# Four chained low-rank layers: where the identity comes from, which queue loads the weights, and where one small product stands in TensorE's order

## What was changed

The identity is no longer loaded: GpSimd writes column minus row into a tile, and VectorE compares it with zero. VectorE, not GpSimd, clears the tile that TensorE's warming matmuls read. The table for the folds (`m16`, `fold16`, `fold64`) is still loaded, at the end of SP's first list, and the three reductions out of it stand later in VectorE's list. All eight weight chunks are issued by SP, W1's chunk 0 first, then W2's four, then W1's other three; before, SP issued five and ScalarE's queue three. The index loads go from SP to GpSimd's queue, the coefficients and b1 from GpSimd's to SP's. In the loop, `low_turn(b-2)` stands behind the first 6 of the 12 matmuls of `second(b-2)`, where before it stood ahead of all 12.

```diff
--- before.py
+++ after.py
@@ -116,6 +116,8 @@
         xts = sb("xts", [P, 2 * P + 2])
         x2s = sb("x2s", [P, P])
         ss = sb("ss", [P, P])
+        row_col = x2s[:, :].bitcast(I32)
+        table = ss[:, :]
         bd23 = sb("bd23", [P, P])
         bdiag = sb("bdiag", [P, B])
         beta = sb("beta", [P, B])
...
@@ -293,15 +298,15 @@
                     return
                 sp.dma_start(out[b], out_sb[b % 2][:, :]).then_inc(out_sent[b % 2], 16)
 
-            sp.dma_start(ident, consts[:, 0:P]).then_inc(ident_in, 16)
-            load_w(2, w2, w2_raw, (0, 2))
-            load_w(1, w1, w1_raw, (1,))
-            for k, src in enumerate((idx1, idx2, idx3)):
-                sp.dma_start(idx_sb[0:1, k * B:(k + 1) * B], src.rearrange("(a n) -> a n", a=1)).then_inc(idx_in, 16)
-            load_w(1, w1, w1_raw, (2, 3))
+            load_w(1, w1, w1_raw, (0,))
+            load_w(2, w2, w2_raw, range(C))
+            load_w(1, w1, w1_raw, range(1, C))
+            sp.dma_start(coeff_sb[:, :], coeff.partition_broadcast(P)).then_inc(coeff_in, 16)
+            sp.dma_start(p1_in[:, :], b1).then_inc(p1_arrived, 16)
             for h, part in enumerate(HALVES):
                 sp.dma_start(w0t[:, part, :], w0.rearrange("(c p) n -> p c n", p=P)[:, part, :]).then_inc(w0_in[h], 16)
             load_x(0)
+            sp.dma_start(table, consts[:, 0:P]).then_inc(table_in, 16)
             sp.wait_ge(idx_in, 48)
             pick_2(0)
             pick_2(1)
@@ -360,17 +365,17 @@
                 nc.gpsimd.tensor_tensor(v_lo[b % 2][0:RANK, :], v_whole[b % 2][0:RANK, :],
                                         v_hi[b % 2][0:RANK, :].bitcast(F32), ALU.subtract).then_inc(v_lo_done, 1)
 
-            nc.gpsimd.memset(s_const[:, :], 0.0).then_inc(zeroed, 1)
+            nc.gpsimd.iota(row_col, [[1, P]], base=0, channel_multiplier=-1).then_inc(row_col_done, 1)
+            for k, src in enumerate((idx1, idx2, idx3)):
+                pool.dma_start(idx_sb[0:1, k * B:(k + 1) * B], src.rearrange("(a n) -> a n", a=1)).then_inc(idx_in, 16)
             nc.gpsimd.iota(lane[:, :], [[0, 1]], base=0, channel_multiplier=1).then_inc(lane_done, 1)
             nc.gpsimd.memset(s48[:, :], 0.0).then_inc(zeroed, 1)
             nc.gpsimd.memset(xts[:, 0:P], 0.0).then_inc(zeroed, 1)
-            pool.dma_start(p1_in[:, :], b1).then_inc(p1_arrived, 16)
-            pool.dma_start(coeff_sb[:, :], coeff.partition_broadcast(P)).then_inc(coeff_in, 16)
-            pool.wait_ge(zeroed, 3)
+            pool.wait_ge(zeroed, 2)
             for t in p1t:
                 for g in (1, 3):
                     nc.gpsimd.tensor_copy(t[:, :, g, :], xts[:, 0:P].rearrange("p (c r) -> p c r", c=C)).then_inc(zeroed, 1)
-            pool.wait_ge(ident_in, 16)
+            pool.wait_ge(ident_done, 1)
             for c in range(1, C):
                 pool.wait_ge(w_in[1][c], 16)
                 d = w1_raw[:, c, c * P:(c + 1) * P]
...
@@ -641,9 +646,9 @@
                 pe.matmul(t, lb[b % 2][:, :], v_lo[b % 2][:, cols], start=False, stop=True)\
                     .then_inc(o_ready, 1)
 
-            pe.wait_ge(zeroed, 1)
+            pe.wait_ge(blank, 1)
             keep_busy(7)
-            pe.wait_ge(ident_in, 16)
+            pe.wait_ge(ident_done, 1)
             g1_turn(0)
             keep_busy(3)
             fold(0)
@@ -687,8 +692,9 @@
                     first(b)
                 if b + 1 < B:
                     x_turn(b + 1)
+                second(b - 2, slice(0, 2))
                 low_turn(b - 2)
-                second(b - 2)
+                second(b - 2, slice(2, C))
                 ranks(b - 2)
                 y_turn(b)
                 low(b - 1)
@@ -802,9 +808,6 @@
                     act.wait_ge(out_sent[b % 2], 16 * (b // 2))
                 act.activation(out_sb[b % 2][:, :], ps_o[b % 2][:, :], ACT.Copy).then_inc(o_done[b % 2], 1)
 
-            act.dma_start(w1_raw[:, 0, :], w1[0:P, :]).then_inc(w_in[1][0], 16)
-            for c in (1, 3):
-                act.dma_start(w2_raw[:, c, :], w2[c * P:(c + 1) * P, :]).then_inc(w_in[2][c], 16)
             g1_round(0)
             for d in range(C):
                 w2_round(d)
...
@@ -983,11 +986,10 @@
                 dve.scalar_tensor_tensor(lw[b % 2][lows, :], ps_s[lows, b % 2 * S:(b % 2 + 1) * S], beta[lows, b:b + 1],
                                          lw[b % 2][lows, :].bitcast(F32), ALU.add, ALU.subtract).then_inc(l_done, 1)
 
-            dve.wait_ge(ident_in, 16)
-            dve.tensor_reduce(m16[:, :], ident.rearrange("p (b r) -> p b r", r=R2), AX.X, ALU.add).then_inc(fold_done, 1)
-            dve.tensor_reduce(fold16[:, :], ident.rearrange("p (b r) -> p r b", r=R2), AX.X, ALU.add)\
-               .then_inc(fold_done, 1)
-            dve.tensor_tensor(fold64[:, :], ident[:, 0:RANK], ident[:, RANK:P], ALU.add).then_inc(fold_done, 1)
+            dve.memset(s_const[:, :], 0.0).then_inc(blank, 1)
+            dve.wait_ge(row_col_done, 1)
+            dve.tensor_scalar(ident, row_col, 0, None, ALU.is_equal).then_inc(ident_done, 1)
+            dve.wait_ge(ident_done, 1)
             diagonal(1, 0, first_diag)
             diagonal(2, 0, diag_added[2])
             diagonal(2, 1, diag_added[2])
@@ -1002,8 +1004,14 @@
             turned_rest("g1", 2, g1t)
             dve.wait_ge(coeff_in, 16)
             dve.tensor_scalar(coeff2[:, :], coeff_sb[:, :], 2.0, None, ALU.mult).then_inc(coeff_ready, 1)
+            dve.wait_ge(table_in, 16)
+            dve.tensor_reduce(m16[:, :], table.rearrange("p (b r) -> p b r", r=R2), AX.X, ALU.add).then_inc(fold_done, 1)
+            dve.tensor_reduce(fold16[:, :], table.rearrange("p (b r) -> p r b", r=R2), AX.X, ALU.add)\
+               .then_inc(fold_done, 1)
+            dve.tensor_tensor(fold64[:, :], table[:, 0:RANK], table[:, RANK:P], ALU.add).then_inc(fold_done, 1)
             dve.wait_ge(fold_done, 3)
-            dve.wait_ge(zeroed, 7)
+            dve.wait_ge(blank, 1)
+            dve.wait_ge(zeroed, 6)
             dve.tensor_copy(s_const[:, R1:R1 + R2], fold16[:, :]).then_inc(scatter_done, 1)
             dve.tensor_copy(s_const[:, RANK + R1:RANK + R1 + R2], fold16[:, :]).then_inc(scatter_done, 1)
             dve.tensor_copy(s48[:, R1 + R2:RANK], fold16[:, :]).then_inc(scatter_done, 1)
```

More of the change, by code:

```diff
@@ L135, in lora_stack_kernel @@
         ps_s = ps("ps_s", [P, D])
-        ident_in = sem("ident_in")
+        table_in = sem("table_in")
         coeff_in = sem("coeff_in")
@@ L154, in lora_stack_kernel @@
         out_sent = [sem(f"out_sent{i}") for i in range(2)]
+        blank = sem("blank")
+        row_col_done = sem("row_col_done")
+        ident_done = sem("ident_done")
         zeroed = sem("zeroed")
@@ L486, in q1_sum @@
                 wait_taken(("p1", 0))
-                pe.wait_ge(zeroed, 7)
+                pe.wait_ge(zeroed, 6)
                 thrice(ps_s[:, :], [lambda d, t=t: t[:, d, :, :].rearrange("p g r -> p (g r)") for t in p1t],
@@ L857, in _ @@
             act.activation(xts[:, P:2 * P + 2], ps_s[:, R1:XR], ACT.Copy).then_inc(xts_done, 1)
-            act.wait_ge(zeroed, 7)
+            act.wait_ge(zeroed, 6)
             act.activation(xts[:, 0:P].rearrange("p (g r) -> p g r", r=R1)[:, 0::2, :],
```

## The program it belongs to

```python
# x: (8, 128, 512) f32, each of the 8 batches b with its own mask, coefficient and adapters
# layer 0: full product plus a masked sign product, weighted per batch
d0 = x @ W0.T + b0 + (x @ (2 * mask[b] - 1)) * coeff[b]
x  = x + d0
# layer 1: full product plus rank 32, A chosen per batch
x  = x + x @ W1.T + 0.5 * (x @ A1[i1[b]]) @ B1.T
# layer 2: full product plus rank 16, A and B chosen per batch
x  = x + x @ W2.T + b2 + 2.0 * (x @ A2[i2[b]]) @ B2[i2[b]].T
# layer 3: rank 16 alone
x  = x + (x @ B3[i3[b]].T) @ A3[i3[b]].T
```

## The kernel as it stood

| | |
|---|---|
| median of 3 runs | 108.88 us (108.72 to 109.54) |
| profiled execution: time, span | 108.84 us, 106.9 us |
| TensorE (PE) busy | 98.9 us (93%) |
| VectorE (DVE) busy | 70.9 us (66%) |
| ScalarE (ACT) busy | 56.0 us (52%) |
| GpSimd (POOL) busy | 47.4 us (44%) |
| chain that ended last | PE 56%, DVE 26%, DMA 7%, issue 5% |
| mean granted TensorE clock | 1.000 |

### Its profile

One profiled execution on the slowest core, in us unless ns is written; L12 is line 12 of the kernel. 1 busy time (PEld: TensorE's weight loads), 2 busy tenths in 40 slices (PEclk: granted clock), 3 DMA queues, 4 the chain that ended last, 5 costly groups with the idle time before them and its releaser, 6 DMA issues.

```text
span 106.9 us, 1798 instructions
## 1 busy us (share of the span) xinstructions
PE 98.9 (93%) x507; PEld 78.0 (73%) x507; DVE 70.9 (66%) x108; ACT 56.0 (52%) x117; POOL 47.4 (44%) x43
## 2 busy tenths in 40 slices
PE   6679999999999999999999999699499999999990
PEld 6555887887488874948874887588388788888980
DVE  0369474692599678653799999999999933403231
ACT  1273842666654664541940985923964964322430
POOL 7303950000030003640070599999999995040220
PEclk9999999999999999999999999999999999999999
DMA  0999999767456999328999994020220212102022
GB/s 16 388 224 374 391 279 311 115 184 245 85 104 129 363 244 317 133 45 281 334 395 344 393 337 179 6 49 0 98 49 0 98 49 97 31 25 98 0 94 103
DMA packets 19726, 18.73 MB, mean 175 GB/s; under 512 B 11030, under 2 KB 11414, under 8 KB 19718
## 3 DMA queue, kind: packets, MB, share of 16 engines
q1 hardware_dynamic: 19062, 17.38, 52.0%
q0 software_dynamic: 224, 0.47, 2.3%
q10 hardware_dynamic: 432, 0.79, 2.1%
HBM read 16.53 MB, written 2.10 MB: 174 GB/s over the span
## 4 chain that ended last, share of the span: by engine, by line
PE 56%; DVE 26%; DMA 7%; issue 5%; ACT 2%; SPq 1%; POOL 0%; DVEq 0%; ACTq 0%; POOLq 0%
DVE m_raw L934 13%; PE ps_a L565 10%; PE ps_o L626 9%; PE ps_t L424 7%; DVE w_raw L934 7%; DMA w_raw<-in_L_cond_W_dram 7%; PE ps_o L469 5%; PE ps_l L482 5%; PE ps_s L482 4%; PE ps_o L475 3%; DVE xs_lo L909 2%; PE ps_l L594 2%; DVE lw L983 1%; PE ps_a L626 1%; DVE x L960 1%
## 5 line engine op out<-in xcount | busy, mean ns | idle before, releaser
L934 DVE SCALAR_TENSOR_TENSOR m_raw<-m_raw,coeff,w0t 128x1024 f32<-128x1024 int32 x12 | 22.7, 1910 | 2.5 <-issue 2.2
L360 POOL TENSOR_TENSOR g1t_lo<-v_whole,g1t_lo 64x512 fp32r<-64x512 f32 x8 | 13.9, 1739 | 17.8 <-ACT g1t_lo L781 17.8
L626 PE MATMUL ps_o<-g_hi,g1t_hi 128*128 128x512 f32 (+1 forms) x64 | 19.4, 386 | 0.0
L565 PE MATMUL ps_a<-m_raw,xt 128*128 128x512 f32 x32 | 14.4, 592 | 0.0
L626 PEld LDWEIGHTS ps_o<-g_hi,g1t_hi 128*128 128x128 f32 x64 | 11.3, 189 | 1.7
L626 PE MATMUL ps_o<-g_lo,g1t_hi 128*128 128x512 f32 (+1 forms) x32 | 12.1, 379 | 0.0
L915 DVE TENSOR_TENSOR g1t_hi<-ps_t,g1t_hi 128x512 fp32r<-128x512 f32 x8 | 5.5, 690 | 7.3 <-ACT g1t_hi L745 7.2
L565 PEld LDWEIGHTS ps_a<-m_raw,xt 128*128 128x128 f32 x32 | 5.8, 190 | 5.7 <-issue 5.4
L352 POOL TENSOR_TENSOR w2t_lo<-w_raw,w2t_hi 128x1024 fp32r<-128x1024 f32 x2 | 5.8, 2911 | 4.4 <-ACT w2t_hi L737 4.4
L934 DVE SCALAR_TENSOR_TENSOR w_raw<-w_raw,coeff,w0t 128x1024 f32<-128x1024 int32 x4 | 7.6, 1942 | 0.0
L960 DVE SCALAR_TENSOR_TENSOR x<-ps_a,xsum,b_sb 128x512 f32<-128x512 f32 x8 | 6.0, 745 | 2.2 <-PE ps_a L579 1.6
(11 more groups left out here) (178 smaller groups left out, 230.7 us busy)
## 6 DMA issues: line engine op xcount, KB each, us to landing
m_raw<-in_mask_Bx4096x_ik_dram SPq DMA_DIRECT2D x12, 512.0 KB, 5.7
x_in<-in_x_dram SPq DMA_DIRECT2D x4, 512.0 KB, 5.8
w_raw<-in_mask_Bx4096x_ik_dram SPq DMA_DIRECT2D x4, 512.0 KB, 6.7
out_dram<-out_sb SPq DMA_DIRECT2D x7, 256.0 KB, 2.0
w_raw<-in_L_cond_W_dram SPq DMA_DIRECT2D x5, 256.0 KB, 6.5
w0t<-in_L_cond_W_dram SPq DMA_DIRECT2D x2, 512.0 KB, 8.1
w_raw<-in_L_cond_W_dram ACTq DMA_DIRECT2D x3, 256.0 KB, 4.9
a_in<-in_L_cond_lora_A_dram SPq DMA_DIRECT2D x8, 64.0 KB, 2.5
```

The costliest lines, as they stand in the source:

```text
L360: nc.gpsimd.tensor_tensor(v_lo[b % 2][0:RANK, :], v_whole[b % 2][0:RANK, :], v_hi[b % 2][0:RANK, :].bitcast(F32), ALU.subtract).then_inc(v ...
L565: last = pe.matmul(ps_a[b % 2][:, :], xt[b % 2][:, c, :], raw[SLOT[b]][:, c, :], start=(c == 0), stop=(c == C - 1))
L626: pe.matmul(t, xb[:, c, h, :], g12[g][:, c, cols], start=(c == 0 and h == 0 and g == 0), stop=False)
L934: dve.scalar_tensor_tensor(raw[SLOT[b]][:, part, :], raw[SLOT[b]][:, part, :].bitcast(I32), coeff2[:, b:b + 1], w0t[:, part, :], ALU.mult, ...
```

## A guess before measuring

The prediction took TensorE to bound the kernel from about 12 to 50 us, with VectorE's mask work setting when `z_add` comes in the loop. It summed 108.9 - 1.35 (start) - 0.8 (loop) = 106.7 us, range 105.3 to 108.3.

## Measured

The kernel now needs 1.5% less time.

The changed kernel takes 107.84 us (median of 20 runs, 106.74 to 109.78) against 109.27 us of the kernel before (20 runs, 108.72 to 109.72, taken beside it). The ratio is 0.9846, with a 95% interval of 0.9821 to 0.9870; it leaves out the changed kernel's six executions more than 1.5% above its fastest, all at a granted clock of 1.00, so where their slowness is the kernel's own, the ratio of the two medians, 0.987, is the fairer one. The faster kernel also scatters more: 3.0 us between its lowest and highest time, 1.0 us before.

A forecast was written before the change was run, and what follows sets the result against it.

The forecast's parts named there:

- its base: Time of the kernel before, from which the forecast subtracted its two gains: 108.9 us.
- In the loop, 2.2 us of waiting less what VectorE takes back, 0.8 us in all.: Loop: six matmuls of `second` (1.4 us) fill TensorE's 2.2 us of waits for `z_add`; 0.8 us won after subtractions.
- Its two subtractions: Loop: 0.6 us for the later low correction in the first two iterations, 0.8 us for waits VectorE's chain keeps.
- At the start, 1.35 us.: Start: the fold's first part ends near 10.4 us instead of 11.76, 1.35 us won.
- the next limit: Start: VectorE's list of 3.9 us, nearly all work, moves up by 0.6 and ends near 10.1 us.
- TensorE works from 12 to 50 us without a break, so what is won ahead of it carries through.: After the fold's first part: TensorE bounds about 12 to 50 us, so the start's 1.35 us counts in full.
- One queue might land W1's chunk 1 a microsecond late: Start: the single queue delays chunk 1 by a microsecond; with a loop loss, 110.2 us; slower by over 1%: 0.05.
- its two terms: Start: chunk 1 a microsecond later; loop: later `low_turn` costs VectorE's chain 0.5 us in several iterations, nothing given back.

## Afterwards

### Why the time fell by 1.5%, and which steps of the prediction held

The main cause has two parts. In the loop, half of the long product `second` now stands ahead of the triangle's product `low_turn` and fills part of TensorE's wait for `z_add`, VectorE's addition ahead of it. From the product with the A2 rows to the last copy out the kernel before took 74.06 us and the changed kernel 73.30, 73.28 and 73.31 in three executions: 0.75 to 0.78 us, each time. With this move alone the same stretch took 73.34 us and the kernel 108.77 us against 109.40. At the start, the fold's first part ends earlier because W1's first two chunks are in use earlier: the identity is added to chunk 0 at 3.71 us instead of 4.97, where the load of the identity and three reductions stood ahead of it, and chunk 1 is there at 7.97 instead of 9.49. The turn of W1's chunk 2 behind the fold's first part starts at 10.56, 10.94 and 11.20 in the three executions, against 11.60 before. With the start alone the kernel took 108.87 us against 109.40. The ratios of the two parts, 0.9955 and 0.9930, multiply to 0.9885, and the measured 0.9846 agrees with that within the intervals.

The prediction, 106.7 us in a range of 105.3 to 108.3, had the direction and both places right and was 1.1 us too low. Of these, 0.4 us are its base, the 108.9 us of three runs where twenty gave 109.27; nearly all of the rest is the start's.

*In the loop, 2.2 us of waiting less what VectorE takes back, 0.8 us in all.* This held: 0.76. Its two subtractions were both off, in opposite directions, and that they cancel is luck. The low correction of the ranks on VectorE was expected to slip by 0.6 us over the first two iterations; it slipped once, by 0.36 us (52.78 to 52.15 us, where the work ahead of it had moved up by 0.99), and the second iteration added nothing (60.65 us instead of 61.29), since VectorE came out of the work ahead of it only at 60.61. Of the waits, 0.8 us was expected to stay, and 1.06 did: the wait of 0.84 us went whole, the one of 1.37 shrank by 0.31 alone, though 1.4 us of the product had been moved ahead of it. There VectorE's chain through the mask work sets when `z_add` comes, as the prediction had said.

*At the start, 1.35 us.* This was over-sized. VectorE's list was to be the next limit, with its end at 10.1 us. In the fastest execution it ended at 9.64, and the chain went through W1's chunk 1 and GpSimd's add of its diagonal, which took 0.99 us instead of 0.50; the part ended at 10.72, 1.04 us earlier. In others W2's chunk 1 came late (6.58 instead of 5.18 us), VectorE's list with it, and as little as 0.4 us was won.

*TensorE works from 12 to 50 us without a break, so what is won ahead of it carries through.* This step failed in some of the executions. Before the change the stretch had no wait, but its loads were there in time by a margin of under a microsecond in places: b1's low part was ready 0.9 us and the low part of the A2 rows 0.2 us ahead of their use. In the fastest execution these loads came earlier as well (VectorE began on the first mask at 18.66 us instead of 19.57, and SP issued the last A2 rows at 23.68 instead of 25.95), and only 0.05 us were given back. In slower ones they did not, and a TensorE that was 0.66 or 0.83 us ahead ran into them. In an execution of 108.70 us, 1.05 us more went between the turn of chunk 2 and the product with the A2 rows than in the fastest one: 0.32 behind b1's low part, which VectorE builds behind the first mask's half, and 0.70 at the A2 rows. With the start alone, an execution of 109.00 us won 0.83 us and lost 0.91 again, 0.83 of it at the one place behind the mask. So the start gives 1.0 us in the best of the profiled executions and nothing in the worst.

Two things lie behind these waits. One is SP's one list, in which 16 small loads with an index each stand between 8 and 26 us; in the execution of 108.70 us it issued the last A2 rows at 25.93. The Trainium skill, in "Perfetto Trace Analysis", section 'What "DMA-bound" means', lists the issuing engine's sequencer as one of the things that can bind, apart from the DMA engines themselves. The trace agrees for these rows: in that execution the chain up to 25.93 us consists of SP's issues and index loads almost alone. The other is the transfer itself. SP issued the first mask at 11.76 us in the fastest execution and at 11.62 in the one with the start alone, and its first half landed 6.8 and 8.7 us later; issued 1.6 us earlier, with the A2 rows and B3 issued ahead of the B2 rows, it took 9.5 us and was there no sooner, at 19.7 us (fastest execution: 18.6). In all three the share of the DMA engines stood at 1.0 from 10 to 20 us. The last A2 rows took from 2.0 to 4.5 us after their issue. So a reordering of SP's list alone did not help. With the A2 rows ahead of the B2 rows the wait went to B3. With B3 ahead too, the A1 rows came late, GpSimd's subtraction for them with them, and a small product of VectorE beside it took 2.07 us instead of 0.22; TensorE waited 0.72 us at 47.5 for the half of mask 2's matrix behind it. The ratio stayed (0.9855, beside 0.9861 of the changed kernel on the same chip).

*One queue might land W1's chunk 1 a microsecond late*, the strongest way to the other side. It did not: with the weights split over SP and ScalarE again, GpSimd began on that chunk at 7.88 us, with one queue at 8.12. (The 110.2 us given for this case is also less than its two terms add up to: 108.9, 1 us and two or more times 0.5.) The Trainium skill, in "DMA: Bandwidth & Descriptors", section "Rules for kernel authors", says that spreading loads over the issuing engines brings no bandwidth and saves only issue time; these two numbers agree. Which of the loads that moved behind the weights (identity, indices, coefficients, b1) had held that chunk back until 9.49 was not tried and stays open, and so does what the order alone is worth.

The wait for the table, 1.74 us on VectorE, cost nothing in the fastest execution: without it the turn of chunk 2 and the product with the A2 rows start at 10.68 and 29.30 us, with it at 10.56 and 29.18. Whether it has a part in the scatter stays open: the four times without it lie within 0.6 us, the twenty with it within 3.0.

### What to carry to other kernels

A stretch in which the main engine never waits says that its inputs came in time, not by how much. Before a gain ahead of such a stretch is counted in full, look up the slack of each load inside it, and whether its issue and its transfer move up with the engine; here, in the slower executions, they did not, and up to 1 us was given back. Before a load is moved up in a list, see whether its issue or its transfer is late. Work for the main engine that needs no fresh input, put ahead of a product that waits, gained 0.75 to 0.78 us in all three profiled executions of the changed kernel, net of the 0.36 us by which what hangs on the delayed product slipped.

### What was not expected of the hardware

- The granted clock fell from 1.00 to 0.50 (2.4 to 1.2 GHz) for about 3.3 us in one execution, of 110.01 us, in which TensorE, from 32.4 us on, had run short transposes and 128-column matmuls with pauses of 0.35 us (of its weight loads) and 0.61 us between them. The twelve matmuls of the product that followed took 4.34 us instead of 2.74. That the pauses brought the fall on is not shown: waits of 0.67 and 0.72 us, in the executions with the start alone and with B3 moved up, left the clock at 1.00.
- The same kind of issue on SP took from 0.42 to 1.42 us (the B2 rows, 32 KB each), and the last A2 issue stood at 23.68 and at 25.93 us in two executions of one kernel; the seven B2 issues ahead of it make up 1.96 us of the difference.
- One of GpSimd's diagonal adds, 128x128, took 0.50 us before and 0.99 us after, both beside VectorE's subtractions of W2.
- VectorE's product of 128x8 took 0.22 us in eight of the ten profiled executions. It took 0.44 and 2.07 us in the two where it stood beside GpSimd's subtraction of 128x1024, and ended with it (44.93 and 46.23 us, GpSimd at 44.91 and 46.20). That the one held up the other was not tried.
